# A two-layer graph transformer: the second mixer's output tile by tile inside the last stage, with 23 gather slots

### Which function is being tuned?

```python
# second mixer, its last steps; N = 1250 nodes, D = 512
out = einsum('bhde,bhnd->bhne', context, q) ...
out = einsum('bnh,dh->bnd', out, w_out)
x = x + gnn(xn) + (out - mean) * rsqrt(var + EPS) * gamma
# last part, on queries = layernorm(x)
q = (queries @ Wq + bq).reshape(-1, 8, 128); q1, q2 = halves of q
s1t, i1 = top_k(q1 @ keys[:, 0].T, 8); s2t, i2 = top_k(q2 @ keys[:, 1].T, 8)
scores, best = top_k(s1t[..., :, None] + s2t[..., None, :], 8)   # of 64
indices = (i1 * 256 + i2) at best                                # 8 heads x 8
inner = einsum('bd,bhkd->bhk', queries, w_down[indices])
vals = relu(inner) * softmax(scores)
x = x + einsum('bhk,bhkd->bd', vals, w_up[indices])
```

### What does the change do?

`mixer_output` of tiles 0 and 1 is made ahead; that of tile t + 2 is made between the heads of tile t, as the norm and the queries of that tile are. MO is two tiles instead of ten. The slots are 23 instead of 24, and none waits for the mixer's output. The first tile's scores of heads 0 and 1 are issued between the two halves of its queries. `mixer_variance`, `add_mixed`, `normalise_tile` and the deviations each move one head later. `gam`, `xcur` and `diag` move to other places on chip.

```diff
-SLOTS = 24
+SLOTS = 23
...
-        MO = ARENA[:, 18432:23552]
+        MO = [ARENA[:, 17920 + 512 * k:18432 + 512 * k] for k in range(2)]
...
-        EARLY = 18
...
-        slot += [ARENA[:, 1024 * k:1024 * k + 1024] for k in (5, 6, 7, 8, 9, 15)]
+        slot += [ARENA[:, 18944 + 1024 * k:19968 + 1024 * k] for k in range(5)]
...
# GpSimd, gathers
-                    if n == EARLY // 4 * 4:
-                        pool.wait_ge(s_mo, T)
...
# ScalarE, up_diagonals
                     if norm and h == 2:
+                        mixer_output(t + 2)
+                    if norm and h == 3:
                         mixer_deviation(t + 2)
-                    if norm and h == 3:
+                    if norm and h == 4:
                         stream_deviation(t + 2)
...
-                act.activation(MO[:, D * t:D * t + D], bank(6 + t % 2), ACT.Copy).then_inc(s_moc, 1)
+                act.activation(MO[t % 2], bank(7 - t % 2), ACT.Copy).then_inc(s_moc, 1)
...
-            mixer_output(2)
...
-            for t in range(3, T):
-                mixer_output(t)
...
# VectorE, down_products
-                    if norm and h == 1:
+                    if norm and h == 2:
                         mixer_variance(t + 2)
-                    if norm and h == 2:
+                    if norm and h == 3:
                         add_mixed(t + 2)
-                    if norm and h == 3:
+                    if norm and h == 4:
                         normalise_tile(t + 2, k)
...
-            v.wait_ge(s_mo, T)
             score_weights(0, 0)
...
# TensorE, up_products
                         scores(t + 1, 2 * h + 1)
+                    if norm and h == 1:
+                        if t > 0:
+                            pe.wait_ge(s_xo, t)
+                        mixer_output(t + 2)
...
-            for t in range(3):
+            for t in range(2):
                 mixer_output(t)
             norm_transpose(0, 0)
             pe.wait_ge(s_xt[3], 1)
             pe.wait_ge(s_w4, 48)
             queries(0, 0)
+            for h in range(AHEAD):
+                scores(0, h)
             queries(0, 1)
-            for h in range(PH):
+            for h in range(AHEAD, PH):
                 scores(0, h)
-                if h in (2, 4, 6):
-                    mixer_output(2 + h // 2)
-            for t in range(6, T):
-                mixer_output(t)
-            pe.wait_ge(s_q4c, PH)
             norm_transpose(1, 1)
```

More of the change, by code:

```diff
@@ L252, in gps_two_layers @@
         qT1 = kT1
-        MO = ARENA[:, 18432:23552]
+        MO = [ARENA[:, 17920 + 512 * k:18432 + 512 * k] for k in range(2)]
         GT = ZF[:, 0:KD * D]
-        gam = ARENA[:, 23552:24064]
+        gam = iota16[:, 0:2 * D].bitcast(F32)
         ab = QR[:, 4608:5120]
@@ L283, in gps_two_layers @@
         vals = WREG[:, 9408:9472]
-        xcur = [ARENA[:, 16896 + 512 * k:17408 + 512 * k] for k in range(2)]
+        xcur = [edgef[:, 0:D], wparts[:, 0:2 * D].bitcast(F32)]
         xnext = [XN[:, 512 * k:512 * k + 512] for k in range(2)]
-        diag = [ARENA[:, 17920 + 128 * k:18048 + 128 * k] for k in range(4)]
+        diag = [ARENA[:, 15360 + 128 * k:15488 + 128 * k] for k in range(4)]
         XNT4 = [XNT[:, 512 * k:512 * k + 512].rearrange("p (i c) -> p i c", i=KD) for k in range(2)]
-        EARLY = 18
         slot = [ARENA[:, 1024 * k:1024 * k + 1024] for k in (0, 1, 2, 3, 4, 10, 11, 12, 13, 14)]
@@ L292, in gps_two_layers @@
         slot += [XNT[:, 1024 * k:1024 * k + 1024] for k in range(1, 5)]
-        assert len(slot) == EARLY
-        slot += [ARENA[:, 1024 * k:1024 * k + 1024] for k in (5, 6, 7, 8, 9, 15)]
+        slot += [ARENA[:, 18944 + 1024 * k:19968 + 1024 * k] for k in range(5)]
         assert len(slot) == SLOTS
@@ L1238, in mixer_variance @@
                 v.sem_inc(s_passed[1], 1)
-                link(v.bn_stats(stat1[0], MO[:, ds(t * D, D)]))
+                link(v.bn_stats(stat1[0], MO[t % 2]))
                 v.sem_inc(s_passed[1], 1)
@@ L1243, in add_mixed @@
             def add_mixed(t):
-                mo, x = MO[:, ds(t * D, D)], X[:, ds(t * D, D)]
+                mo, x = MO[t % 2], X[:, ds(t * D, D)]
                 v.wait_ge(s_sd1, t + 1)
@@ L1754, in mixer_output @@
                 for j in range(KD):
-                    last = mm(bank(6 + t % 2), qT1[:, NP * j + P * t:NP * j + P * t + P], M1[:, D * j:D * j + D],
+                    last = mm(bank(7 - t % 2), qT1[:, NP * j + P * t:NP * j + P * t + P], M1[:, D * j:D * j + D],
                               start=j == 0, stop=j == KD - 1)
```

### What did one profiled run look like?

How to read it: one execution, slowest core, us unless ns; L and a number is a source line. 1 busy time by engine, 2 the same in 40 slices (tenths; PEclk the granted TensorE clock), 3 DMA queues, 4 the chain that set the end, 5 groups by cost and what they waited for, 6 DMA issues and landing times.

```text
span 1953.0 us, 28424 instructions
## 1 busy us (share of the span) xinstructions
PE 1709.9 (88%) x8675; PEld 932.4 (48%) x8675; DVE 1271.1 (65%) x3337; ACT 413.2 (21%) x992; POOL 931.3 (48%) x1130
## 2 busy tenths in 40 slices
PE   5979999999789997899998789889787988988787
PEld 3428777877343443444445434434343443434332
DVE  4439888887465213811243598887879788887854
ACT  2100000000210120200122134333333333333222
POOL 1007666665301252000000477777777777777773
PEclk8979999999786898999999899999999999989889
DMA  4000000000402474200001789999999999999996
GB/s 153 0 0 2 2 2 2 2 2 2 141 1 81 131 166 97 86 0 0 0 0 66 258 345 401 409 410 409 410 410 409 409 405 408 396 398 403 408 394 256
DMA packets 118862, 384.42 MB, mean 197 GB/s; under 512 B 14188, under 2 KB 19692, under 8 KB 118746
## 3 DMA queue, kind: packets, MB, share of 16 engines
q0 software_dynamic: 97536, 348.17, 46.9%
q1 hardware_dynamic: 21210, 34.70, 5.1%
HBM read 368.73 MB, written 14.09 MB: 196 GB/s over the span
## 4 chain that ended last, share of the span: by engine, by line
PE 54%; DMA 12%; DVE 11%; POOL 8%; issue 6%; ACT 2%; DVEq 0%; POOLq 0%; SPq 0%; ACTq 0%
PE PS L1509 12%; PE PS L1796 9%; DMA ARENA<-in_L_ffn_w_dram,WREG 8%; POOL ARENA L678 6%; PE PS L1495 5%; PE PS L1678 4%; DMA XNT<-in_L_ffn_w_dram,WREG 3%; DVE ARENA L1331 3%; PE PS L1769 3%; PE PS L1592 2%; PE PS L1614 2%; PE PS L1625 2%; PE PS L1559 2%; PE PS L1715 2%; PE PS L1666 2%
## 5 line engine op out<-in xcount | busy, mean ns | idle before, releaser
L678 POOL DMA_INDIRECT ARENA<-in_L_ffn_w_dram,WREG x426 | 419.2, 984 | 439.5 <-DVE WREG L1306 291.6
L1796 PE MATMUL PS<-ARENA 128*128 128x512 f32 x852 | 415.1, 638 | 89.1 <-ACT ARENA L824 89.0
L824 ACT ACTIVATE ARENA<-ident,WREG 128x128 f32<-128x128 f32 x640 | 231.2, 396 | 526.5 <-DVE WREG L1335 330.3
L598 POOL TENSOR_TENSOR XNT<-WREG,wparts 128x128 bf16 x400 | 217.8, 567 | 251.0 <-issue 141.8
L1331 DVE CUSTOM_DVE_ANT_0 ARENA<-ARENA 128x512 f32<-128x512 f32 x426 | 278.5, 689 | 82.2 <-DMA ARENA<-in_L_ffn_w_dram,WREG 81.5
L1796 PEld LDWEIGHTS PS<-ARENA 128*128 128x128 f32 x852 | 170.1, 205 | 311.4 <-issue 169.7
L1509 PEld LDWEIGHTS PS<-XNT,WREG 128*128 128x128 bf16 x2800 | 164.0, 98 | 36.0 <-issue 32.8
L1012 DVE TENSOR_SCALAR WREG<-iota,edgef,windows 128x1280 bf16<-128x1280 int16 x280 | 167.8, 654 | 16.5 <-PE PS L1509 16.3
L1509 PE MATMUL PS<-XNT,WREG 128*128 128x128 bf16 x2800 | 173.9, 219 | 0.0
L1796 PE MATMUL PS<-XNT,ARENA 128*128 128x512 f32 x212 | 110.6, 647 | 41.4 <-ACT ARENA L824 41.4
L678 POOL DMA_INDIRECT XNT<-in_L_ffn_w_dram,WREG x106 | 104.1, 982 | 41.9 <-issue 29.6
(11 more groups left out here) (350 smaller groups left out, 2241.1 us busy)
## 6 DMA issues: line engine op xcount, KB each, us to landing
ARENA<-in_L_ffn_w_dram,WREG POOLq DMA_INDIRECT x426, 12.8
ARENA<-in_L_ffn_W_dram SPq DMA_DIRECT2D x12, 512.0 KB, 5.0
WREG<-in_L_mix_w_qkv_T_dram SPq DMA_DIRECT2D x1, 3072.0 KB, 10.6
X<-in_x_dram SPq DMA_DIRECT2D x1, 2560.0 KB, 10.7
norm_rows<-XN SPq DMA_DIRECT2D x10, 256.0 KB, 3.3
stream_rows<-X SPq DMA_DIRECT2D x10, 256.0 KB, 2.1
X<-stream_rows SPq DMA_DIRECT2D x10, 256.0 KB, 4.4
out_dram<-X SPq DMA_DIRECT2D x9, 256.0 KB
```

The costliest lines, as they stand in the source:

```text
L598: return pool.tensor_tensor(ohd[o].rearrange("p (q c) -> p q c", q=4), eq32[:, ds(b * WIN, WIN)].unsqueeze(1).to_broadcast([P, 4, WIN]), w ...
L678: pool.indirect_dma_start(slot[n % SLOTS], None, d["L1_ffn_w"], bass.IndirectOffsetOnAxis(ap=rowid[k][:, g:g + 1], axis=0)).then_inc(s_gat ...
L824: act.activation(diag[g % 4], ident[:, :], ACT.Copy, scale=vals[:, g:g + 1]).then_inc(s_dg, 1)
L1796: last = mm(bank(6 + k), diag[g % 4], slot[(t * GPT + g) % SLOTS][:, D:2 * D], start=g == 0, stop=g == GPT - 1)
```

### How long did it take before?

| | us |
|---|---|
| median of 3 runs (1956.14 to 1962.68) | 1960.64 |
| the profiled execution's own time | 1954.73 |
| its span in the profile | 1953.0 |
| TensorE busy | 1709.9 (88%) |
| VectorE busy | 1271.1 (65%) |
| GpSimd busy | 931.3 (48%) |
| ScalarE busy | 413.2 (21%) |
| the gathers' DMA queue, share of 16 engines | 46.9% |

### What was expected?

The last stage was taken as bound by its gathers, so by when their stream starts without holes and how slots feed it. 1960.6 - 20.5 at the start + 5 for slot waits = 1945 us, range 1934 to 1960.

### Did it help?

Faster: a run takes 0.73% less time than it did.

| | before | after |
|---|---|---|
| median of 6 runs each, us | 1961.56 (1956.14 to 1963.84) | 1946.59 (1942.13 to 1948.60) |
| the profiled execution's own time | 1954.73 | 1946.17 |
| its span | 1953.0 | 1944.5 |
| TensorE busy | 1709.9 | 1707.4 |
| first mixer output starts, in the span | 1046.05 | 1050.76 |

The ratio is 0.9927, with a 95% interval of 0.9911 to 0.9942: 15 us faster, where 15.6 us were predicted. It is faster by more than 0.3%.

What follows compares the result with a forecast made beforehand.

Steps and rivals of the forecast that it cites:

- The stage is bound by its stream of gathers: Last stage: 640 gathers of 512 KB bound it, each 0.98 to 0.99 us busy with 0.30 us of issue between.
- some 20 us off the time of the first sum: Chain ahead of the stage: 22.9 us of mixer outputs leave TensorE; VectorE's search over six heads then limits, so some 20 us.
- The scores of two heads between the halves of the queries: First tile's start: first gather comes 3 us forward, but this is hidden behind the same chain to the first sums.
- One slot fewer: Stage start: only 20 gathers instead of 24 go ahead of the first sum, but the next group needs one sum, not four.
- Gather 24, the first that had to wait for sums before: GpSimd's stream: gather 24 goes out at about 1106 us, 20 to 21 us earlier than 1127.09.
- Some 5 us given back within the stage: Within the stage: eight mixer outputs of 3.5 us delay TensorE's freeing of slots; waits of 13.8 + 2.1 + 4.4 us grow some 5 us.
- The way by which the change could have lost: Within the stage: slots have no reserve, eight tiles each lose 3.5 us, 28 us against 20.5 won, 1968 us; slower given 0.08.

### Why was the prediction right?

The predicted time was 1945 us and the measured one 1946.59 us. The main cause is the one that was forecast. Before, TensorE made 22.9 us of mixer outputs in the chain that led to the first weighted sum. GpSimd could issue only 24 gathers ahead of that sum, with a wait of 7.6 us for the last output among them, and then waited 15.0 us for slots. Without the outputs the first sum comes 17.5 us sooner (56.45 instead of 73.94 us after the first mixer output starts), 14.4 us sooner if the scores keep their old order, and the stream of gathers, which fills the rest of the kernel, runs without a long hole that much sooner. With the outputs' work put back ahead of the stage on TensorE, its results unused, and all else kept as changed, the kernel took 1960.96 us, 1.0003 of before (0.9988 to 1.0019): nothing of the gain was left in the time, though no gather waited for an output any more.

- The stage is bound by its stream of gathers: this held. 606 of them took 790 us in both kernels, 0.98 to 0.99 us busy and 0.30 us between, and an earlier start came out at the end nearly whole.
- The prediction took some 20 us off the time of the first sum, with VectorE's search as what then limits: 17.5 us came, and the search (15.4 us) does stand in the chain now. The missing part is for the most part TensorE's clock. Before, the outputs filled most of TensorE's waits (behind one of 3.48 us that was left, an output took 5.33 us in place of 3.63), and the second tile's queries, which are in the chain, took 7.43 us at a granted clock of 1.00. Without them TensorE waited 2.91 us for the first tile's norm and 5.30 us for VectorE's search. Behind the first wait the granted clock was 0.83 over ten us, and half of the first tile's queries took 5.48 us. Behind the second it was 0.50 over ten us, its low level of 1.2 GHz, and 0.84 over the next ten, and the second tile's queries took 10.11 us. With unused matmuls in these waits the two took 3.85 and 7.43 us, and the first sum came at 53.97 us: 20.0 us ahead of before, with 5.3 us of the unused matmuls in the chain. By the Trainium skill, "TensorE: Matmul & The Clock Gate", section "What's actually happening", TensorE runs at 1.2 GHz after idling and at 2.4 GHz once it has been busy. The trace agrees: the clock fell with the wait of 5.30 us, and with the waits filled the same two stretches had 0.85 and 1.00.
- The scores of two heads between the halves of the queries, 3 us for the first gather and hidden behind the chain: this step was wrong. With their order put back alone the kernel took 1950.30 us, 3.7 us more (5.3 us by the ratios to before), and the first gather and the first sum both came 3.0 us later. The first scores and VectorE's search behind them stand in the chain in both kernels. Before, the chain ran through the search, to scores that waited for it, and then through the 22.9 us of outputs. In the changed kernel it runs through the search to the last scores, and behind them TensorE does the second tile's queries. A start of the search 3 us sooner moves all that follows. Even with the outputs' work put back and the new order kept the first sum was at 70.8 us, 3.2 us sooner than before; that kernel differs from before in more than the order, so this last figure is not shown to be the order's alone. The first gather itself came only 1.7 us before its old time: the first half of the queries was slower by 1.6 us.
- One slot fewer, made good by the next group's need of one sum in place of four: right. With 23 slots alone the kernel before took 1960.26 us, 1.0007 of before (0.9994 to 1.0020), and gather 24 came 0.9 us later.
- Gather 24, the first that had to wait for sums before, was put 20 to 21 us earlier: it was 16.7 us. Of the 3.8 us between, the clock is most: with TensorE's waits filled it was 19.9 us.
- Some 5 us given back within the stage: 3.2 us from gather 24 to the last gather. By one trace each, most of it is TensorE's work and not the slot: with a quarter of that work the stretch took 800.9 us, against 803.8 us with all of it and 800.6 us before. So of the eight outputs of 3.5 us, 28 us, some 25 us cost the stream nothing.

So 20.5 - 5 = 15.5 us had been put down, and 16.7 - 3.2 - 0.4 = 13.2 us are in the traces, 15.0 us in the medians. The two misses, 3.8 us too much at the front and 1.8 us too much given back, are of opposite sign, and so the sum came closer than its first term. That the medians agree with it within 2 us is in part luck. The way by which the change could have lost, in which each tile loses the whole 3.5 us of its output, did not come.

What stays open: whether unused work in the waits gains anything in the timed runs (1943.91 against 1946.59 us, with overlapping intervals), how much of the 3.2 us is TensorE's work, as the timed runs don't resolve it, and how much the slot costs within the stage, 1.1 us in one pair of traces, which is as much as four kernels alike in the stage differ there.

### What carries over to other kernels?

Where a stage is bound by a stream of transfers, ask what the first free slot waits for, and move out of that chain all work that is needed only later; here 22.9 us of it left the chain, the first sum came 14.4 us sooner by that alone, and the 28 us of work put into the stage cost 3.2 us there, since most of it fell into TensorE's spare time. Work that seems to stand in the way may also have kept TensorE's clock up, so an estimate of what is left should be made at the low clock. And read the chain from its start before a small change is called hidden: here the first scores stood ahead of the whole chain, and their new order counted in full (3 us).

### What did the runs show of the hardware?

A run of 64 matmuls of 128x128, float32, took 7.43 us at a granted clock of 1.00 and 10.11 us where TensorE had waited before it and the granted clock was 0.50 to 0.84. With one unused product behind each head's scores, and a whole unused output ahead of the first tile's queries, the clock was 0.85 in place of 0.50 in the stretch from 1080 to 1090 us. VectorE beside it was busy for 8.35 us in place of 9.07 and GpSimd for 7.50 in place of 7.57.

GpSimd's stream of gathers of 512 KB ran at one every 1.30 us (606 in 790 us), in the kernel before as in the changed one.
